# A top-64 search restaged: one copy of the scores, three counts, and eight lists of 256 keys

### What does this kernel compute?

```python
attn = jnp.einsum('bhqd,bhkd->bhqk', q, k) / math.sqrt(DK)        # T = 2048, 16 heads, DK = 8
dense = jnp.einsum('bhqk,bhkd->bhqd', jax.nn.softmax(attn, axis=-1), v)
_, idx = jax.lax.top_k(attn, TOPK)                                # TOPK = 64
...
attn_sp = jnp.where(keep, attn, jnp.float32(-1000000000.0))
sparse = jnp.einsum('bhqk,bhkd->bhqd', jax.nn.softmax(attn_sp, axis=-1), v)
out = gate * dense + (1.0 - gate) * sparse
```

### What was edited?

The search is rewritten. VectorE moves a tile's scores once from the banks to memory (taking the row maximum on the way), in a ring of four. ScalarE makes the three counts from this copy, 2048 keys at once; the first count of every fourth tile is made by VectorE. GpSimd works out the two following thresholds tile by tile, with operands of 128 x 1. TensorE computes the scores again into the other four banks, on top of two products that put a large negative number onto all keys above the last threshold. VectorE takes the eight largest of each of eight lists of 256 keys out of these banks and, from the 64 candidates, the 16 largest. Rows that 16 ranks or a full list cannot settle are flagged as before. The programs of VectorE and GpSimd are written out for all 256 tiles instead of looping.

```diff
-Z0 = 1.8627
-HAZ = 0.889
-WINDOW = 7
-KBIG = 1e20
+Z0, AIM, STEP = 1.91, 56.5, 0.78
+SLOPE = 1.0 / (16.0 * AIM * AIM)
+REJECT = 2.0 ** 60
...
+    RING, GROUP, KEPT, LISTS, DEPTH = 4, 8, 3, 8, 16
+    PART = T // LISTS
+    WANT = 2.0 * AIM - T
...
+        s = [tb(f"f_s{b}", [P, T]) for b in range(RING)]
+        sign = [s[b][:].bitcast(BF16)[:, 0:T] for b in range(RING)]
+        cand = [tb(f"f_cand{b}", [P, 8 * LISTS]) for b in range(2)]
...
+            def fill_scores(h, i, first):
+                if not first:
+                    pe.wait_ge(s_moved, NT * h + i)
+                for j in range(NB):
+                    last = score(0, h, i, j, True)
+                last.then_inc(s_filled, 1)
+            def fill_near(h, i, first):
+                t = NT * h + i
+                for j in range(NB):
+                    if not first:
+                        pe.wait_ge(near_read, LISTS * t - LISTS + 2 * j + 2)
+                    pe.matmul(ps[:, NB + j], reject[:], ones[:].to_broadcast([P, BLK]), start=True, stop=False,
+                              skip_group_check=True)
+                pe.wait_ge(c2_done, t + 1)
+                for j in range(NB):
+                    pe.matmul(ps[:, NB + j], reject[:], sign[i % RING][:, j * BLK:(j + 1) * BLK], start=False, stop=False,
+                              skip_group_check=True)
+                for j in range(NB):
+                    score(NB, h, i, j, False).then_inc(near_filled, 1)
+            def run(h, first=False, last=False):
+                for i in range(NT):
+                    if i >= 3:
+                        fill_near(h, i - 3, first and i == 3)
+                    elif not first:
+                        fill_near(h - 1, NT + i - 3, False)
+                    if i + 1 < NT:
+                        fill_scores(h, i + 1, False)
+                    elif not last:
+                        fill_scores(h + 1, 0, False)
...
+            def count0(h, i, first):
+                t = NT * h + i
+                act.wait_ge(s_moved, t + 1)
+                if not first:
+                    act.wait_ge(c0_done, t)
+                act.activation(unused[0][:], s[i % RING][:], ACT.Sign, bias=nt0[:, ds(t, 1)],
+                               accum_out=c0[:, i:i + 1]).then_inc(c0_done, 1)
+            def count1(h, i, first):
+                t = NT * h + i
+                act.wait_ge(t1_ready, t + 1)
+                if not first:
+                    act.wait_ge(c1_done, t)
+                act.activation(unused[1][:], s[i % RING][:], ACT.Sign, bias=b1[:, i:i + 1],
+                               accum_out=c1[:, i:i + 1]).then_inc(c1_done, 1)
+            def count2(h, i):
+                t = NT * h + i
+                act.wait_ge(t2_ready, t + 1)
+                act.activation(sign[i % RING], s[i % RING][:], ACT.Sign, bias=nt0[:, ds(t, 1)],
+                               accum_out=c2[:, ds(t, 1)]).then_inc(c2_done, 1)
+            def run(h, first):
+                for i in range(NT):
+                    if i >= 3:
+                        count2(h, i - 3)
+                    elif not first:
+                        count2(h - 1, NT + i - 3)
+                    if i >= 1:
+                        count1(h, i - 1, first and i == 1)
+                    elif not first:
+                        count1(h - 1, NT - 1, False)
+                    if i % 4 != 3:
+                        count0(h, i, first and i == 0)
...
+            def move(t):
+                dve.wait_ge(s_filled, t + 1)
+                if t >= RING:
+                    dve.wait_ge(near_filled, NB * (t - RING + 1))
+                dve.tensor_scalar(s[t % RING][:], ps[:, 0:NB].rearrange("p a k -> p (a k)"), 1.0, None, ALU.mult, ALU.max,
+                                  accum_out=mx_all[:, t:t + 1]).then_inc(s_moved, 1)
+            def count0(t):
+                dve.wait_ge(opposite, 1)
+                dve.wait_ge(s_moved, t + 1)
+                dve.wait_ge(c0_done, t)
+                dve.tensor_scalar(unused[0][:], s[t % RING][:], t0[:, t // 4:t // 4 + 1], None, ALU.is_ge, ALU.add,
+                                  accum_out=c0[:, t % NT:t % NT + 1]).then_inc(c0_done, 1)
+            def largest(t, n):
+                if n == 0 and t >= 2:
+                    dve.wait_ge(sorted_, 3 * (t - 1))
+                if n % 2 == 0:
+                    dve.wait_ge(near_filled, NB * t + n // 2 + 1)
+                dve.max(cand[t % 2][:, 8 * n:8 * n + 8],
+                        ps[:, NB + n // 2, (n % 2) * PART:(n % 2 + 1) * PART]).then_inc(near_read, 1)
+            def limit(t):
+                g = t // GROUP
+                if t % GROUP == 0 and g >= KEPT:
+                    dve.wait_ge(settled, g - KEPT + 1)
+                dve.wait_ge(near_read, LISTS * t + LISTS)
+                dve.reduce_max(bound[g % KEPT][:, t % GROUP:t % GROUP + 1], cand[t % 2][:, 7::8], AX_X).then_inc(bounded, 1)
+            def rank(t, r):
+                g = t // GROUP
+                if r:
+                    dve.wait_ge(sorted_, 3 * t + 2)
+                dve.max(top[g % KEPT][:, t % GROUP, 8 * r:8 * r + 8], cand[t % 2][:]).then_inc(sorted_, 1)
+            def drop(t):
+                dve.wait_ge(sorted_, 3 * t + 1)
+                dve.wait_ge(bounded, t + 1)
+                dve.match_replace(cand[t % 2][:], top[t // GROUP % KEPT][:, t % GROUP, 0:8], cand[t % 2][:], NEG).then_inc(sorted_, 1)
+            move(0)
+            for t in range(H1 * NT + 4):
+                near, done = t - 3, t - 4
+                if t < H1 * NT and t % 4 == 3:
+                    count0(t)
+                if done >= 0:
+                    limit(done)
+                    rank(done, 0)
+                for n in range(LISTS):
+                    if 0 <= near < H1 * NT:
+                        largest(near, n)
+                    if n == 2 and done >= 0:
+                        drop(done)
+                if t + 1 < H1 * NT:
+                    move(t + 1)
+                if done >= 0:
+                    rank(done, 1)
...
+            def two(out, a, x, y, f, g):
+                do(pool.tensor_scalar(out, a, x, y, f, g))
+            def step1(t):
+                i = t % NT
+                if t:
+                    pool.wait_ge(t2_ready, t)
+                pool.wait_ge(c0_done, t + 1)
+                if t % 4 == 3:
+                    two(inv[:], c0[:, i:i + 1], 2.0, 2.0 * AIM, ALU.mult, ALU.add)
                 else:
+                    two(inv[:], c0[:, i:i + 1], T + 2.0 * AIM, 1.0, ALU.add, ALU.mult)
+                tt(inv[:], inv[:], minus1[:], ALU.pow)
+                two(gap[:, i:i + 1], inv[:], -0.25 / AIM, sd0[:, t:t + 1], ALU.add, ALU.mult)
+                pool.tensor_tensor(b1[:, i:i + 1], nt0[:, t:t + 1], gap[:, i:i + 1], ALU.add).then_inc(t1_ready, 1)
+                if t % 4 == 3:
+                    two(c0[:, i:i + 1], c0[:, i:i + 1], 2.0, -float(T), ALU.mult, ALU.add)
+            def step2(t):
+                i = t % NT
+                pool.wait_ge(t1_ready, t + 1)
+                pool.wait_ge(c1_done, t + 1)
+                two(over[:], c1[:, i:i + 1], -WANT, 1.0, ALU.add, ALU.mult)
+                tt(den[:], c0[:, i:i + 1], c1[:, i:i + 1], ALU.subtract)
+                two(inv[:], den[:], den[:], 0.004, ALU.mult, ALU.add)
+                tt(inv[:], inv[:], minus1[:], ALU.pow)
+                two(inv[:], inv[:], den[:], gap[:, i:i + 1], ALU.mult, ALU.mult)
+                two(cross[:], c0[:, i:i + 1], -WANT, over[:], ALU.add, ALU.mult)
+                two(inv[:], sd0[:, t:t + 1], SLOPE, inv[:], ALU.mult, ALU.add)
+                two(cross[:], cross[:], 0.0, inv[:], ALU.is_lt, ALU.mult)
+                two(inv[:], sd0[:, t:t + 1], -SLOPE, cross[:], ALU.mult, ALU.add)
+                pool.tensor_scalar(nt0[:, t:t + 1], inv[:], over[:], b1[:, i:i + 1], ALU.mult, ALU.add).then_inc(t2_ready, 1)
+            def settle(g, n):
+                gs, e = slice(GROUP * g, GROUP * g + GROUP), top[g % KEPT]
+                pool.wait_ge(t1_ready, min(GROUP * g + n + GROUP + 6, H1 * NT))
+                if n == 0:
+                    pool.wait_ge(sorted_, 3 * GROUP * (g + 1))
...
+                    tt(sure[:], pick[:, :, 0], bound[g % KEPT][:], ALU.subtract)
+                    two(sure[:], sure[:], 0.0, 1.0, ALU.is_ge, ALU.mult)
+                    tt(sure[:], sure[:], hot[:, :, 0], ALU.mult)
+                    two(sd0[:, gs], sure[:], -1.0, 1.0, ALU.mult, ALU.add)
+                    pool.sem_inc(settled, 1)
...
+            pool.tensor_scalar(t0[:], nt0[:, 3::4], -1.0, 0.0, ALU.mult, ALU.add).then_inc(opposite, 1)
+            pool.wait_ge(opposite, 1)
+            two(sd0[:], sd0[:], 4.0 * AIM * STEP, 0.0, ALU.mult, ALU.add)
+            for t in range(H1 * NT + GROUP + 5):
+                if t % NT == 0:
+                    pool.sem_clear(chain)
+                    count[0] = 0
+                if 1 <= t <= H1 * NT:
```

(238 more changed lines are left out.)

66 lines of the change are left out of this document (removed).

### What did one profiled run look like?

One profiled execution on the slowest core, in us unless ns is written; L12 is line 12 of the kernel. 1 busy time (PEld: TensorE's weight loads), 2 busy tenths in 40 slices (PEclk: granted clock), 3 DMA queues, 4 the chain that ended last, 5 costly groups with the idle time before them and its releaser, 6 DMA issues. The chain is left out here.

```text
span 5235.0 us, 69332 instructions
## 1 busy us (share of the span) xinstructions
PE 3988.2 (76%) x15954; PEld 1749.9 (33%) x16194; DVE 3245.2 (62%) x4602; ACT 3208.7 (61%) x5695; POOL 1237.4 (24%) x4627
## 2 busy tenths in 40 slices
PE   6999998999646666666666666666403999999987
PEld 4577776555411111111111111111101333333344
DVE  3222322344553888888888888887987666666635
ACT  1223322111179999999999999999602555555531
POOL 0000000000235454444554444554300000000000
PEclk7556855899777777777777777777656999999998
DMA  0000000000152000000000000000000000000000
GB/s 14 4 1 0 0 0 0 13 11 11 32 65 75 0 0 0 0 0 0 0 0 0 0 0 0 0 0 0 0 0 17 14 14 20 15 14 14 7 10 22
DMA packets 24276, 49.04 MB, mean 9 GB/s; under 512 B 6144, under 2 KB 13872, under 8 KB 24080
## 3 DMA queue, kind: packets, MB, share of 16 engines
q1 hardware_dynamic: 24208, 48.24, 4.1%
HBM read 34.20 MB, written 14.02 MB: 9 GB/s over the span
## 5 line engine op out<-in xcount | busy, mean ns | idle before, releaser
L1074 PE MATMUL banks<-f_k,f_q 128*128 (+1 forms) x3983 | 1501.9, 510 | 888.6 <-DVE f_near_sb L1171 478.0
L1106 ACT ACTIVATE f_junk<-banks,f_nt 128x1024 bf16<-128x1024 f32 x1024 | 1148.3, 1173 | 23.2 <-PE banks L1074 21.5
L1074 PEld LDWEIGHTS banks<-f_k,f_q 128*128 (+1 forms) x4096 | 419.5, 116 | 1970.2 <-issue 1525.8
L1712 DVE SCALAR_TENSOR_TENSOR b_em<-banks,b_e 128x512 f32<-128x512 f32 x1024 | 650.8, 684 | 332.7 <-ACT b_e L1652 195.3
L1652 ACT ACTIVATE b_e<-banks 128x512 f32<-128x512 f32 x1024 | 536.8, 606 | 452.1 <-PE banks L1566 352.9
L1171 DVE SCALAR_TENSOR_TENSOR f_near_sb<-banks,f_sgn,f_rej 128x1024 f32<-128x1024 f32 x512 | 633.8, 1279 | 286.1 <-ACT f_rej L1112 284.8
L1160 DVE TENSOR_REDUCE f_maxhalf<-banks 128x1024 f32 (+1 forms) x512 | 601.7, 1219 | 170.9 <-ACT f_junk L1106 140.3
L1112 ACT ACTIVATE f_rej<-banks,f_biask,f_sgnk 128x1024 f32<-128x1024 f32 x512 | 595.3, 1231 | 50.1 <-PE banks L1074 49.8
L1106 ACT ACTIVATE f_junk<-banks,nt 128x1024 bf16<-128x1024 f32 x512 | 578.1, 1169 | 56.6 <-PE banks L1074 56.6
L1141 DVE MAX8 f_e<-f_near_sb 128x8 f32<-128x2048 f32 x256 | 585.0, 2285 | 2.0
L1589 PE MATMUL banks<-b_e,b_v 128*32 128x512 f32 x2048 | 490.6, 598 | 0.0
(11 more groups left out here) (388 smaller groups left out, 5683.0 us busy)
## 6 DMA issues: line engine op xcount, KB each, us to landing
f_q<-parts_q SPq DMA_DIRECT2D x36, 128.0 KB
f_k<-parts_k SPq DMA_DIRECT2D x36, 128.0 KB
stacks_q<-f_q SPq DMA_DIRECT2D x4, 1152.0 KB
stacks_k<-f_k SPq DMA_DIRECT2D x4, 1152.0 KB
b_km<-stacks_k SPq DMA_DIRECT2D x16, 288.0 KB
b_q<-stacks_q SPq DMA_DIRECT2D x16, 288.0 KB
b_kt<-stacks_k SPq DMA_DIRECT2D x16, 288.0 KB
e_gu<-in_w_gu SPq DMA_DIRECT2D x17, 184.0 KB, 2.3
```

The source lines that it names most:

```text
L1074: last = pe.matmul(ps[:, 4 * (p % 2) + j], qs[:, ds(h, 1), ds(i * P, P)].rearrange("p a q -> p (a q)"), ks[:, ds(h, 1), j * BLK:(j + 1) * ...
L1106: act.activation(junk[p % 2][:, h * HALF:(h + 1) * HALF], half_row(p, h), ACT.Sign, bias=slot["nt"][s][:, ds(i, 1)] if s else nt0[:, ds(v ...
L1712: dve.scalar_tensor_tensor(out=em[j % KEPT][:], in0=ps[:, T_BANK[j % BATCH]], scalar=0.0, in1=e[j % KEPT][:], op0=ALU.is_ge, op1=ALU.mult) ...
```

### What were the times without the change?

| | before |
|---|---|
| median of three runs | 5284.04 us (5244.15 to 5326.37) |
| the profiled execution, its own time | 5236.67 us |
| its span | 5235.0 us |
| busy, share of the span | PE 76%, DVE 62%, ACT 61%, POOL 24% |
| search, first count to last rank | 1474.4 to 3825.4 us |
| sorting of the flagged tiles | 3833 to 3983 us, three tiles |

### Did it help?

New time over old: 0.957, so faster.

The changed kernel takes 5029.66 us (median of four runs, 5011.1 to 5080.4) where the kernel before takes 5305.2 (median of four): a ratio of 0.957, 95% interval 0.944 to 0.970. The forecast was 4980 us, between 4780 and 5200. A median takes in every run of a kernel, a ratio only the runs within 1.5% of its kernel's fastest.

A forecast was written before the change was run, and what follows sets the result against it. VectorE was to bound the search at 7.5 us a tile: 1920 us plus 60 for filling and draining, 1980, so 370 of 2351 go; 70 return for flagged tiles, net 300 us, giving 4980 us, range 4780 to 5200.

The forecast's parts named there:

- ScalarE's load: In the search: ScalarE goes from eight passes of 1024 keys a tile to 2.75 of 2048, about 6.2 us.
- The pace: Time per tile in the search: VectorE's 7.5 us, from 7.1 of work and 0.4 for waits.
- MAX8 of 256 keys: VectorE's ranking in the search: eight a tile at 0.42 us each, 3.4 us.
- the short instructions: VectorE's five short instructions a tile in the search, about 0.9 us.
- The cycle through GpSimd: In the search: second count 2.3 us, then thirteen GpSimd operations on single columns, about 6.6 us a tile.
- The price of 0.28: GpSimd's single-column operations in the search: eleven at 0.28 us each with their gaps.
- The first count of every fourth tile on VectorE: In the search: VectorE takes a quarter of a count, 0.6 us a tile; ScalarE keeps 2.75 passes.
- The flagged tiles: Tiles the search cannot settle: four or five instead of three at 48.6 us each, 70 us back.
- The case feared: Some dozen or more flagged tiles, VectorE's short bank instructions 0.55 us: about 5620 us; slower by over 2%: 0.10.
- filling and draining: Start and end of the search: 60 us added to 1920 us, making 1980.

### Why was the prediction right about the time, and not about what sets it?

The main cause of the gain: before, ScalarE was busy 1184 of 1200 us of the search with eight half-row passes a tile, six for the counts and two for the ranking, and set a pace of 8.9 us; with 2.75 whole-row counts from a copy in memory it is busy 717 of 1000 us, and the pace became 7.76 us: one turn of a loop in which ScalarE's second count and GpSimd wait for each other (with GpSimd's order of work turned it fell to 6.69). The search fell from 2351 to 1997 us, 354 us; two more flagged tiles took about 97 of it back. These are the groups of the kernel before in its steady stretch, 2200 to 3400 us (count, busy us, mean ns, idle before):

```profile
L1106 ACT ACTIVATE f_junk<-banks,f_nt 128x1024 bf16<-128x1024 f32 x536 | 596.2, 1139 | 15.7 <-PE banks L1074 14.3
L1112 ACT ACTIVATE f_rej<-banks,f_biask,f_sgnk 128x1024 f32<-128x1024 f32 x269 | 310.9, 1219 | 0.0
L1106 ACT ACTIVATE f_junk<-banks,nt 128x1024 bf16<-128x1024 f32 x270 | 301.6, 1142 | 0.0
...
L1141 DVE MAX8 f_e<-f_near_sb 128x8 f32<-128x2048 f32 x134 | 306.0, 2284 | 0.0
```

The MAX8 that every tile has once makes it 134 tiles of 8.9 us (the prediction read 136 of 8.8), with 1075 passes on ScalarE, eight a tile, and 15.7 us of waiting. That ScalarE set the pace before is read from this and was not tried by a run of its own; what sets the new pace was tried.

- **ScalarE's load, forecast 6.2 us a tile.** It measured 5.6 us (717 us for 129 tiles): a whole-row count took 2.0 us where twice the half-row pass, 2.26, had been put in. Right in direction; this load does not set the new pace, though the second count is part of the loop that does.
- **The pace, forecast as VectorE's 7.5 us, 7.1 of work and 0.4 of waits.** This is the step that failed: VectorE does not set the pace, and it works 6.05 us a tile (781 us for 129 tiles), not 7.1. MAX8 of 256 keys lasts 0.415 us as forecast, but a run of them from the banks starts one every 0.33 us, since each begins before the one before has ended (five take 1.74 us). Eight of them take 2.83 us a tile instead of 3.4; the short instructions overlap too (three of 0.57 us together pass in 0.42). A tile without a first count, and without a wait, takes VectorE 5.4 us (2502.18 to 2507.57 in the trace).
- **The cycle through GpSimd, forecast 6.6 us.** It runs from a tile's second count on ScalarE over GpSimd's ten operations behind it (step2) and the four for the next tile's first step (step1) to that tile's second count. It was seen but sized too small, and it is what sets the pace, at 7.76 us. Its count of 2.3 us was right: in a traced turn of 7.85 us the count took 2.28, the ten operations 3.98 and the four 1.59. There are fourteen operations, not thirteen, and the twelve without a power start every 0.35 us on average, not every 0.28: (3.98 + 1.59 - two powers of 0.67 with their gaps)/12. The price of 0.28 came from an operation on two tensors (0.20 us and its gap); those that take one or two columns as scalars last 0.26 to 0.34 us by themselves. Of the 1.27 us by which this turn is longer than forecast, these twelve make 4.23 - 3.08 = 1.15, and the powers, 0.67 instead of 0.6 each, nearly all the rest.
- **Proof of that loop.** With only GpSimd's order turned, so that the ten operations of one tile no longer stand ahead of the four of the next, the pace fell to 6.69 us and the ratio to the kernel before from 0.957 to 0.900. Three idle operations on the loop cost 0.86 us a tile, the same three where GpSimd waits 0.09.
- **The first count of every fourth tile on VectorE**, forecast as a relief of ScalarE. With ScalarE taking all of them the pace was the same 7.76 us: this part of the change is worth nothing at this pace, since the first count (2.0 us) runs beside GpSimd's ten operations (4.0 us).
- **The flagged tiles, forecast four or five at 48.6 us.** Five, at 48.6 us each ((3724.0 - 3529.4)/4). Right. The case feared, a dozen flagged tiles or more and 0.55 us for each MAX8, did not come.

That the time came out is luck in part. VectorE's work was put 1 us too high and the loop 1.2 us too low, and the forecast pace of 7.5 us stood close to the measured 7.76 without naming what makes it. With VectorE alone sized right, the same reasoning would have taken the loop's 6.6 us as the pace: an estimate of 256 x 0.9 = 230 us less, 4750 us, below the stated range. A third error helped: 60 us had been added for filling and draining, where the search of 1997 us leaves about 10 beside 256 tiles of 7.76; this made up for most of the 66 us that the pace was too short, so that the search forecast at 1980 us took 1997.

### What carries over to other kernels?

When no engine is near full and two of them wait for each other once in every tile, add up one turn of that loop, with its gaps, before the engines' loads: here, moving a quarter of the first counts from one engine to another left the pace at 7.76 us, and turning the order of the operations on GpSimd, busy for only 663 of 1000 us, took it to 6.69. To tell a loop from a load, put the same idle operations once on the loop and once where the engine waits. Price chains of tiny operations by how far apart they start, and with the same kinds of operands.

### What did the runs show that was not expected?

The stage in front of the search, which no kernel here changes, differed by more than 120 us from one execution to another. These are its products of 64 x 192 in the first layer's attention (ns minimum/median/maximum, first and last start), in the run in which ScalarE took every first count and in the run with three idle GpSimd operations added on the loop:

```profile
L397 PE MATMUL banks<-w_k,w_q x512: 322/524/687, 216.8 to 849.0; 64*128 64x192 f32 x171
```
```profile
L397 PE MATMUL banks<-w_k,w_q x512: 521/524/686, 217.3 to 972.2; 64*128 64x192 f32 x171
```

And TensorE's clock in that stage, from 215 to 860 us (the third number from the end is the granted clock as a share of 2.4 GHz), in the same two runs:

```profile
215.00:860.00 645.00, 642.25 (x2518) 467.62 (x2518) 160.64 (x443) 199.00 (x670) 32.61 (x61) 0.63 0.00 1
```
```profile
215.00:860.00 645.00, 643.12 (x2106) 463.95 (x2107) 136.71 (x376) 167.81 (x563) 31.14 (x59) 0.50 0.00 1
```

At 0.50, the lower level of 1.2 GHz throughout, the stage ends at 972 us and no product is shorter than 521 ns; at 0.63 some run at 322 ns and it ends at 849. The kernel before had 0.60 and 875 us in its profile, the changed one 0.55 and 925: from this the changed kernel's first count came 44 us later (6 of these 50 us were regained on the way to it), and this is why the paces in the search, not the whole times, are compared above. TensorE is busy 642 or 643 of the 645 us either way; why it is granted more in one execution than in another no run here shows. The Trainium skill (TensorE: Matmul & The Clock Gate, What's actually happening) says that the number of slow products at a kernel's start varies from run to run, and puts the price of this start under 1% of a typical span. The traces show such a variation in another place, a stage that begins only at 217 us, and a larger one: 123 us of some 5000, 2.5%.
